# A graph network on one core: one table of sums instead of two, with every scattering add waiting for the landing of the one before

## The chip, the cores and the metric

The kernel runs on one core of a Trainium2 chip. The core has five engines: TensorE (PE, with its weight loads as PEld), VectorE (DVE), ScalarE (ACT), GpSimd (POOL) and SyncE (SP, which here only issues DMA transfers). Each has a queue of its own that it works through in order, and they meet at semaphores. DMA transfers are issued by SP and POOL, and add 16 to a semaphore when they have landed. The metric is the time of one execution in microseconds of device time; lower is better.

## The reference, cut to what matters

Two graph layers follow each other over 50000 nodes of 128 features and 50000 edges that are sorted by `dst`. The first is an attention over each node's incoming edges. The second, which the change touches, weighs the neighbours of each `src` node and sums them per node:

```python
row, col = (edge_index[0], edge_index[1])          # src, dst
h = jax.nn.relu(xc @ W1[:d] + xn @ W1[d:] + b1)    # xc = x[row], xn = x[col]
mask = jax.nn.sigmoid(h @ W2 + b2)[:, 0]
seg_sum = jax.ops.segment_sum(mask, row, num_segments=n)
w = mask / (seg_sum[row] + 1e-09)
agg = jax.ops.segment_sum(w[:, None] * xn, row, num_segments=n)
deg = jax.ops.segment_sum(jnp.ones_like(mask), row, num_segments=n)
out_emb = jnp.where((deg > 0)[:, None], 0.5 * x + 0.5 * agg, x)
return jax.nn.relu(out_emb @ Wl + bl)
```

`x` is the layer's normalized input, and the layer's result is added to what went in. The three sums per node (128 features, the mask, the count of edges) are the 130 columns of a row of `sums`.

## The kernel before

The program is a row of stages, each a block of five queues, with a barrier in between: constants, edges, `nodes_in` (normalizes and projects the nodes), `attention`, `joints`, `messages`, `nodes_out`. The order on each engine is that of its own code; nothing reorders it.

The edges lie on 128 partitions with 392 columns each, and the edge stages work in 28 chunks of 14 columns (`EC`, `ECHUNKS`) with two buffers. `edge_chunks` and the like write the first two chunks out one by one and run the others in a loop of two chunks per turn; POOL in `messages` writes out the first two and the last two, so that chunks 2 to 25 are in its loop.

`attention` also zeroes the tables of sums: SP writes `zeros` into 1792 rows of each table per chunk (L893), after the chunk's gathers (L858) have landed. POOL there issues 14 gathers and 14 scatters (L865) per chunk.

In `messages` POOL issues two sorts of indirect DMA, one per column of a chunk. `pick` (L1330) gathers 128 rows of `node_pairs` for the chunk two further on. `add` (L1336) scatters 128 rows of 130 numbers and adds them to `sums`, by the indices in `at_out` (tile `me_to`). Rows that share a `src` within one column were summed before by a matmul, so that within one add no row comes twice; but two adds may hit the same row, and must not be under way together on the same table. There are two tables, `sums[0]` for even columns and `sums[1]` for odd ones, each with a semaphore: an add waits for the landing of the add two before it. In the program adds and gathers take turns, `add(j)`, `pick(j+1)`, `add(j+1)`. Other engines wait for the adds too: DVE before it overwrites the indices of two chunks before (L1429), ACT before it overwrites their rows.

How POOL waits differs inside and outside a loop. A helper counts a semaphore up behind each wait whose value is not a constant:

```python
def wait_apart(eng, past, sem, value):
    wait_past(eng, sem, value)
    if not isinstance(value, int):
        eng.sem_inc(past, 1)
```

`nodes_out` works in 40 chunks of up to 1280 nodes (`NC` = 10 rows per partition), in seven buffers, with loads issued five chunks ahead. SP loads the chunk's rows of `sums[0]` into `total`, then the node rows into `x1` (tile `no_x`). POOL waits until the first has landed and issues a load of `sums[1]` that adds to `total` (L1579). DVE takes statistics of `x1` (L506), and in `scales`, part 1, waits for the sum (L1633); a matmul, a bias and a residual follow, and SP stores the result.

Of the kernel before, what the change touches and what calls it, by code (L numbers as in the profile page):

```python
# [792 lines left out]
def attention(nc, m, k, e, by_src, by_dst, pairs, h_rev, sums, joint):  # L793
# [58 lines left out]
    with nc.Block() as block:  # L852
# [28 lines left out]
        @block.sync  # L881
        def _(sp):

            wait_apart(sp, k.sp_past, set_up, 1)

            def chunk(c, b, turn):
                wait_apart(sp, k.sp_past, ready, c + 1)
                sp.dma_start(dst_rows[b][:, :, :], by_dst[:, bass.ds(c * EC, EC), :]).then_inc(streamed[b], 16)
                if not (isinstance(c, int) and c == 0):
                    store_h(c - 1, 1 - b)  # L890
                wait_apart(sp, k.sp_past, picked[b], PICKS * (turn + 1))
                for table in sums:
                    sp.dma_start(table[bass.ds(c * (P * EC), P * EC), :].rearrange("(p j) f -> p (j f)", p=P),  # L893
                                 zeros[:, :]).then_inc(zeroed, 16)

            def store_h(c, b):
                wait_apart(sp, k.sp_past, norm_done, NT * (c + 1))
                sp.dma_start(h_rev[:, bass.ds((ECHUNKS - 1 - c) * EC, EC), :], h_rows[b][:, :, :]).then_inc(h_out[b], 16)

            edge_chunks(sp, chunk)  # L900
            store_h(ECHUNKS - 1, 1)
            wait_apart(sp, k.sp_past, zeroed, 16 * 2 * ECHUNKS)
            for b in range(2):
                wait_apart(sp, k.sp_past, h_out[b], 16 * (ECHUNKS // 2))

# [359 lines left out]
def messages(nc, m, k, e, halves, h_rev, sums):  # L1265
# [34 lines left out]
    assert HF * SLOTS + EC <= 2 * 512  # L1300
    landed = m.sems("me_landed", 2)
    picked = m.sems("me_picked", 2)
    added = m.sems("me_added", 2)
    ready, set_up, ends_in, keep_in, scanned = (m.sem("me_indices"), m.sem("me_set_up"), m.sem("me_ends_in"),
                                                m.sem("me_keep_in"), m.sem("me_scanned"))
    turn_done, turn_kept, q_done, q_kept, r_done, r_kept = (m.sem("me_turn_done"), m.sem("me_turn_kept"), m.sem("me_q_done"),
# [2 lines left out]
        m.sem("me_step"), m.sem("me_dotted"), m.sem("me_masked"), m.sem("me_msg_done"), m.sem("me_to_done"),  # L1309
        m.sem("me_v_done"), m.sem("me_v_kept"), m.sem("me_out_free"))  # L1310
    STEPS = 3 + NT
    PER = EC // 2

    assert NT % 2 == 0

# [10 lines left out]
    with nc.Block() as block:  # L1326
        @block.gpsimd
        def _(pool):
            def pick(b, j):
                pool.indirect_dma_start(prod[b][:, j, :], None, halves[:, :],  # L1330
                                        bass.IndirectOffsetOnAxis(at_in[b][:, j:j + 1], 0)).then_inc(picked[b], 16)

            def add(c, b, j):

                wait_apart(pool, k.pool_past, added[j % 2], 16 * (PER * c + j // 2))
                pool.indirect_dma_start(sums[j % 2][:, :], bass.IndirectOffsetOnAxis(at_out[b][:, j:j + 1], 0),  # L1336
                                        out[b][:, j, :], None, compute_op=ALU.add).then_inc(added[j % 2], 16)

            def chunk(c, b, ahead=True):

                if ahead:
                    wait_apart(pool, k.pool_past, ready, c + 3)
                    pick(b, 0)
                wait_apart(pool, k.pool_past, v_kept, NV * c + NV)
                wait_apart(pool, k.pool_past, to_done, c + 1)
                for j in range(EC):
                    add(c, b, j)
                    if ahead and j + 1 < EC:
                        pick(b, j + 1)

            for b in range(2):
                wait_apart(pool, k.pool_past, ready, b + 1)
                for j in range(EC):
                    pick(b, j)
            chunk(0, 0)
            chunk(1, 1)
            with pool.Fori(1, ECHUNKS // 2 - 1) as t:
                chunk(2 * t, 0)
                chunk(2 * t + 1, 1)
            chunk(ECHUNKS - 2, 0, ahead=False)  # L1360
            chunk(ECHUNKS - 1, 1, ahead=False)
            for b in range(2):
                wait_apart(pool, k.pool_past, added[b], 16 * PER * ECHUNKS)

        @block.sync
        def _(sp):
# [7 lines left out]
        def _(v):  # L1374
# [25 lines left out]
            def chunk(c, b, turn, after=True):  # L1400
# [23 lines left out]
                    match(c + 1, 1 - b)  # L1424
                at(3)
                if not (isinstance(c, int) and c < 2):
                    for table in range(2):
                        v.wait_ge(added[table], 16 * PER * (c - 1))
                v.tensor_scalar(at_out[b][:, :], to_f[:, :], k.trash[:, :], None, op0=ALU.add).then_inc(to_done, 1)  # L1429
                v.wait_ge(picked[b], 16 * EC * (turn + 1))  # L1430
                z = prod[b]
# [21 lines left out]
        @block.scalar  # L1453
        def _(act):
            def spread(c, b, turn):
                act.wait_ge(landed[b], 16 * (turn + 1))
                wait_past(act, scanned, c)
                act.activation(ends[:, :, 1:SLOTS].rearrange("p f j -> p j f"), h_in[b][:, :, :], ACT.Copy).then_inc(ends_in, 1)
                act.activation(keep[:, :, 1:SLOTS], e.go_on_rev[:, bass.ds(c * EC, EC)].unsqueeze(1).to_broadcast([P, HF, EC]),
                               ACT.Copy).then_inc(keep_in, 1)  # L1460

            act.wait_ge(set_up, 1)
            spread(0, 0, 0)

            def chunk(c, b, turn, after=True):
                for g, (j, n) in enumerate(tgroups):
                    act.wait_ge(turn_done, NT * c + g + 1)
                    wait_past(act, q_done, NT * c + g - 1)
                    act.activation(turned[g % 2][:, 0:n, :], ps_t[:, 0:n * P].rearrange("p (j f) -> p j f", j=n),
                                   ACT.Copy).then_inc(turn_kept, 1)  # L1470
                if after:
                    spread(c + 1, 1 - b, turn + b)
                act.wait_ge(dotted, c + 1)
                wait_past(act, msg_done, c)
                act.activation(mask, logit[:, :], ACT.Sigmoid, bias=k.b2[:, :]).then_inc(masked, 1)  # L1475
                if not (isinstance(c, int) and c < 2):
                    for table in range(2):
                        act.wait_ge(added[table], 16 * PER * (c - 1))
                for g, (j, n) in enumerate(vgroups):
                    q = NV * c + g  # L1480
                    act.wait_ge(v_done, q + 1)
                    act.activation(out[b][:, j:j + n, :], ps_v[(NV * b + g) % 2][:, 0:n * AGG].rearrange("p (j f) -> p j f", j=n),
                                   ACT.Copy).then_inc(v_kept, 1)

            chunks_but_last(act, chunk)
# [48 lines left out]
def nodes_out(nc, m, k, pairs, sums, out):  # L1534
# [8 lines left out]
    ps_t = [m.ps(f"no_ps_t{i}") for i in range(2)]  # L1543
    ps_y = [m.ps(f"no_ps_y{i}") for i in range(2)]
    x_in = m.sems("no_x_landed", NB_OUT)
    half_in = m.sems("no_half_landed", NB_OUT)
    summed = m.sems("no_summed", NB_OUT)
    stored = m.sems("no_stored", NB_OUT)
    moments, varied, rooted, scaled, biased, norm_done = (m.sem("no_moments"), m.sem("no_varied"), m.sem("no_rooted"),
                                                          m.sem("no_scaled"), m.sem("no_biased"), m.sem("no_norm_done"))  # L1550
# [5 lines left out]
    with nc.Block() as block:  # L1556
        @block.sync
        def _(sp):
            def body(now, *ahead):
                coming = ahead[-1]  # L1560
                if coming:
                    p, n = coming.parts, coming.tiles
                    wait_apart(sp, k.sp_past, stored[coming.buf], 16 * coming.turn)
                    sp.dma_start(total[coming.buf][0:p, 0:n, :], coming.rows(sums[0], slice(0, AGG))).then_inc(half_in[coming.buf], 16)
                    sp.dma_start(x1[coming.buf][0:p, 0:n, :], coming.rows(pairs, slice(0, D))).then_inc(x_in[coming.buf], 16)
                if now:
                    wait_apart(sp, k.sp_past, res_done, now.c + 1)
                    sp.dma_start(now.rows(out, slice(0, D)), x1[now.buf][0:now.parts, 0:now.tiles, :]).then_inc(stored[now.buf], 16)

            node_chunks(sp, body, lead=NB_OUT - 2, buffers=NB_OUT)  # L1570
            for h in range(NB_OUT):
                wait_apart(sp, k.sp_past, stored[h], 16 * uses(h, NB_OUT))

        @block.gpsimd
        def _(pool):
            def body(coming):
                p, n = coming.parts, coming.tiles
                wait_apart(pool, k.pool_past, half_in[coming.buf], 16 * (coming.turn + 1))
                pool.dma_start(total[coming.buf][0:p, 0:n, :].rearrange("p j f -> p (j f)"),  # L1579
                               coming.rows(sums[1], slice(0, AGG)).rearrange("p j f -> p (j f)"),  # L1580
                               accum_op=ALU.add).then_inc(summed[coming.buf], 16)

            node_chunks(pool, body, lead=0, buffers=NB_OUT)

        @block.vector
        def _(v):
# [31 lines left out]
            def scales(ch, part):  # L1618
# [8 lines left out]
                elif part == 1:  # L1627
                    v.wait_ge(moments, 3 * ch.c + 2)
                    v.tensor_tensor(s[0:p, 3, 0:n], s[0:p, 1, 0:n], s[0:p, 1, 0:n], op=ALU.mult)
                    v.tensor_scalar(s[0:p, 2, 0:n], s[0:p, 2, 0:n], 1.0 / D, None, op0=ALU.mult).then_inc(moments, 1)  # L1630
                    v.wait_ge(summed[ch.buf], 16 * (ch.turn + 1))

                    v.tensor_scalar(s[0:p, 8, 0:n], a[0:p, 0:n, D], 1e-9, 2.0, op0=ALU.add, op1=ALU.mult)  # L1633
                    v.tensor_scalar(s[0:p, 11, 0:n], a[0:p, 0:n, D + 1], 1.0, -0.5, op0=ALU.min, op1=ALU.mult).then_inc(step, 1)  # L1634
# [115 lines left out]
def program(nc, x, src, dst, coeffs, lin_weight, lin_bias, att_src, att_dst, w1, b1, w2, b2, wl, bl, out):  # L1750
    def scratch(name, shape, dt=F32):
        return nc.dram_tensor(name, shape, dt, kind="Internal").ap()
# [2 lines left out]
    by_dst = scratch("by_dst", [P, T, XD])  # L1755
    pairs = scratch("node_pairs", [N, PAIR])
    h_rev = scratch("h_rev", [P, T, D])
    sums = [scratch(f"sums{i}", [P * T, AGG]) for i in range(2)]
    by_low, by_key = (scratch(name, [P * T, 2], I32) for name in ("edges_by_low", "edges_by_dst"))

    with ExitStack() as outer:
# [51 lines left out]
```

## Time and profile before

| | |
|---|---|
| median of 3 runs | 3337.15 us (3334.47 to 3337.5) |
| the profiled execution | 3333.7 us, its span 3332.1 us |
| busiest engines over the span | POOL 66%, DVE 61%, PE 39%, ACT 36% |
| adds in `messages` (L1336) | 392, mean 1589 ns on POOL |
| gathers in `messages` (L1330) | 392, mean 983 ns on POOL |
| accumulating loads in `nodes_out` (L1579) | 39 of 650.0 KB and one of 40.6 KB |

The span runs from the first to the last instruction on the core; the rest of the execution's time lies around it. A busy POOL in these stages is POOL writing the descriptors of a DMA; the transfer itself comes after that and shows as a wait of somebody else. In a timeline row the bracket gives how long the engine was idle before the instruction and what ended that; "issue" means that the engine waited for nothing that the profile shows.

### The profile page before, as it was taken

To read this page: it belongs to the slowest core of one execution; us is meant where nothing else is said; L and a number is where in the kernel's file an instruction comes from. 1 tells how busy PE (TensorE), PEld (TensorE's weight loads), DVE (VectorE), ACT (ScalarE), POOL (GpSimd) and SP (SyncE) were. 2 spreads that over 40 slices of the span, in tenths; PEclk is the share of its full clock that TensorE was granted. 3 is DMA by queue.
4 is the path that set the end of the run, shared out by engine and by line. 5 is a ranking of instruction groups with operands and counts; after the bars stand their busy time and mean duration, and the time that the engine had idled before them with its cause. 6 is when DMAs were issued, how large, how long until landed. Compare 5 with 4: busy or idle time off the path is not lost. (4 is left out here: it accounts for less than half of the span.)

```text
span 3332.1 us, 35181 instructions
## 1 busy us (share of the span) xinstructions
PE 1309.3 (39%) x7862; PEld 1193.9 (36%) x7862; DVE 2029.2 (61%) x6073; ACT 1203.6 (36%) x2743; POOL 2205.3 (66%) x2014
## 2 busy tenths in 40 slices
PE   0778888121112112211243333333233333217666
PEld 0778888121112112211133323332222333216555
DVE  3676776677776777677455444444434444339999
ACT  1777777233333333333222222112122221126665
POOL 3777775577777777777458888888888888830100
PEclk9888888556555655655556666665666666556677
DMA  2688887444544544454224333333333333379997
GB/s 74 244 304 315 296 313 301 163 158 161 168 147 158 172 157 151 157 176 145 83 84 70 64 63 63 53 64 64 64 63 63 63 55 50 40 174 282 288 294 217
DMA packets 272205, 501.53 MB, mean 151 GB/s; under 512 B 40748, under 2 KB 194742, under 8 KB 267156
## 3 DMA queue, kind: packets, MB, share of 16 engines
q1 hardware_dynamic: 153348, 338.24, 28.3%
q0 software_dynamic: 118800, 162.66, 24.8%
q8 instruction: 20, 0.33, 0.0%
q14 instruction: 37, 0.30, 0.0%
HBM read 234.58 MB, written 285.43 MB: 156 GB/s over the span
## 5 line engine op out<-in xcount | busy, mean ns | idle before, releaser
L1336 POOL DMA_INDIRECT sums<-me_out,me_to x392 | 622.8, 1589 | 129.2 <-issue 116.3
L865 POOL DMA_INDIRECT node_pairs<-at_out,put_at x392 | 412.3, 1052 | 145.6 <-issue 119.0
L858 POOL DMA_INDIRECT at_src<-by_src,src_at x392 | 374.0, 954 | 156.6 <-issue 109.1
L605 POOL DMA_INDIRECT dst_rows<-in_x_dram,in_dst_at x392 | 370.2, 944 | 148.3 <-issue 113.7
L1330 POOL DMA_INDIRECT me_prod<-node_pairs,me_at x392 | 385.5, 983 | 123.1 <-issue 117.4
L1060 PE MATMUL at_ps_t<-ident,at_h 128*128 128x128 f32 x392 | 102.4, 405 | 830.5 <-ACT at_h L1041 738.0
L1060 PEld LDWEIGHTS at_ps_t<-ident,at_h 128*128 128x128 f32 x392 | 72.3, 212 | 846.4 <-ACT at_h L1041 846.1
L1517 PE MATMUL me_ps_q<-w_dst,me_turned 128*128 128x128 f32 x784 | 142.0, 345 | 458.3 <-DVE me_prod L1435 458.3
L1517 PEld LDWEIGHTS me_ps_q<-w_dst,me_turned 128*128 128x128 f32 x784 | 130.7, 255 | 468.5 <-issue 465.5
L1429 DVE TENSOR_SCALAR me_to<-me_to_f,trash 128x14 int32<-128x14 f32 x28 | 6.6, 235 | 429.4 <-DMA sums<-me_out,me_to 429.4
L1387 DVE SCALAR_TENSOR_TENSOR me_same<-me_ps_r,me_keys,upto 128x128 f32<-128x128 f32 x392 | 115.2, 348 | 226.8 <-PE me_ps_r L1495 226.8
L1579 POOL DMA_DIRECT2D no_total<-sums x40 | 34.1, 852 | 324.2 <-DMA no_total<-sums 324.2
L1526 PE MATMUL me_ps_v<-me_msg,me_same 128*128 128x130 f32 x784 | 157.7, 388 | 201.5 <-DVE me_msg L1448 201.5
L1526 PEld LDWEIGHTS me_ps_v<-me_msg,me_same 128*128 128x128 f32 x784 | 151.5, 297 | 210.5 <-issue 180.1
L1723 PE MATMUL no_ps_y<-wl,no_turned 128*128 128x128 f32 (+1 forms) x782 | 180.4, 384 | 111.9 <-ACT no_turned L1682 85.8
L1723 PEld LDWEIGHTS no_ps_y<-wl,no_turned 128*128 128x128 f32 (+1 forms) x782 | 150.5, 277 | 147.9 <-ACT no_turned L1682 107.7
L1475 ACT ACTIVATE me_held<-me_logit,b 128x14 f32<-128x14 f32 x28 | 7.7, 275 | 518.0 <-DVE me_logit L1442 518.0
L764 PE MATMUL ps_a<-proj,turned 128*128 128x132 f32 (+1 forms) x782 | 174.9, 310 | 0.0
L765 PE MATMUL ps_b<-w_src,turned 128*128 128x128 f32 (+1 forms) x782 | 170.9, 305 | 0.0
L1014 DVE TENSOR_TENSOR at_out<-at_ps_p,b 128x512 f32<-128x512 f32 x112 | 67.3, 622 | 166.7 <-PE at_ps_p L1070 164.9
L715 ACT ACTIVATE src_rows<-pair_rows,small 128x128 f32<-128x128 f32 x391 | 167.0, 491 | 0.6 <-DVE small L656 0.6
L1694 ACT ACTIVATE no_mixed<-no_x,no_small 128x128 f32<-128x128 f32 x391 | 165.6, 485 | 1.0 <-DVE no_small L1650 1.0
(258 smaller groups left out, 4538.7 us busy)
## 6 DMA issues: line engine op xcount, KB each, us to landing
sums<-zeros SPq DMA_DIRECT2D x56, 910.0 KB, 5.6
node_pairs<-pair_rows SPq DMA_DIRECT2D x39, 1280.0 KB
at_dst<-by_dst SPq DMA_DIRECT2D x28, 924.0 KB, 8.9
by_src<-src_rows SPq DMA_DIRECT2D x39, 660.0 KB
by_dst<-dst_rows SPq DMA_DIRECT2D x39, 660.0 KB
no_total<-sums SPq DMA_DIRECT2D x39, 650.0 KB, 8.1
no_total<-sums POOLq DMA_DIRECT2D x39, 650.0 KB, 9.2
h_rev<-at_h SPq DMA_DIRECT2D x28, 896.0 KB, 3.8
```

Source lines behind the costliest of these rows:

```text
L605: pool.indirect_dma_start(dst_rows[coming.buf][:, j, 0:D], None, x[:, :], bass.IndirectOffsetOnAxis(dst_at[coming.buf][:, j:j + 1], 0)).th ...
L715: act.activation(src_rows[ch.buf][0:p, j, 0:D], pair_rows[ch.buf][0:p, j, 0:D], ACT.Relu, bias=s[0:p, 7, j:j + 1], scale=s[0:p, 6, j:j + 1])
L764: pe.matmul(ps_a[b][0:p, i * XT:(i + 1) * XT], turned[b][:, i, 0:p], k.proj[:, 0:XT], start=True, stop=True)
L765: ins = pe.matmul(ps_b[b][0:p, i * D:(i + 1) * D], turned[b][:, i, 0:p], k.w1_src[:, :], start=True, stop=True)
L858: pool.indirect_dma_start(src_rows[b][:, j, :], None, by_src[:, :], bass.IndirectOffsetOnAxis(src_at[b][:, j:j + 1], 0)).then_inc(picked[b ...
L865: pool.indirect_dma_start(pairs[:, :], bass.IndirectOffsetOnAxis(put_at[b][:, j:j + 1], 0), out_rows[b][:, j, :], None, bounds_check=N - 1 ...
L1060: ins = pe.transpose(ps_t[:, i * P:(i + 1) * P], h_rows[b][:, EC - 1 - (j + i), :], k.ident[:, :])
L1330: pool.indirect_dma_start(prod[b][:, j, :], None, halves[:, :], bass.IndirectOffsetOnAxis(at_in[b][:, j:j + 1], 0)).then_inc(picked[b], 16)
L1336: pool.indirect_dma_start(sums[j % 2][:, :], bass.IndirectOffsetOnAxis(at_out[b][:, j:j + 1], 0), out[b][:, j, :], None, compute_op=ALU.ad ...
L1517: ins = pe.matmul(ps_q[g % 2][:, i * D:(i + 1) * D], turned[g % 2][:, i, :], k.w1_dst[:, :], start=True, stop=True)
L1526: ins = pe.matmul(ps_v[(NV * b + g) % 2][:, i * AGG:(i + 1) * AGG], same[b][:, j + i, :], msg[:, j + i, :], start=True, stop=True)
L1723: ins = pe.matmul(y, turned[b][:, i, 0:p], k.wl[:, :], start=True, stop=True)
```

## The change

There is one table, `sums`, and one semaphore, `added`. Every add waits until all adds before it have landed. `attention` zeroes one table. `nodes_out` loads `total` once, and POOL has no part in it.

```diff
@@ attention, SP
-                for table in sums:
-                    sp.dma_start(table[bass.ds(c * (P * EC), P * EC), :].rearrange("(p j) f -> p (j f)", p=P),
-                                 zeros[:, :]).then_inc(zeroed, 16)
+                sp.dma_start(sums[bass.ds(c * (P * EC), P * EC), :].rearrange("(p j) f -> p (j f)", p=P),
+                             zeros[:, :]).then_inc(zeroed, 16)
@@ messages, POOL
-                wait_apart(pool, k.pool_past, added[j % 2], 16 * (PER * c + j // 2))
-                pool.indirect_dma_start(sums[j % 2][:, :], bass.IndirectOffsetOnAxis(at_out[b][:, j:j + 1], 0),
-                                        out[b][:, j, :], None, compute_op=ALU.add).then_inc(added[j % 2], 16)
+                wait_apart(pool, k.pool_past, added, 16 * (EC * c + j))
+                pool.indirect_dma_start(sums[:, :], bass.IndirectOffsetOnAxis(at_out[b][:, j:j + 1], 0),
+                                        out[b][:, j, :], None, compute_op=ALU.add).then_inc(added, 16)
@@ messages, DVE (and ACT likewise)
-                    for table in range(2):
-                        v.wait_ge(added[table], 16 * PER * (c - 1))
+                    v.wait_ge(added, 16 * EC * (c - 1))
@@ nodes_out, SP
-                    sp.dma_start(total[coming.buf][0:p, 0:n, :], coming.rows(sums[0], slice(0, AGG))).then_inc(half_in[coming.buf], 16)
+                    sp.dma_start(total[coming.buf][0:p, 0:n, :], coming.rows(sums, slice(0, AGG))).then_inc(sum_in[coming.buf], 16)
@@ nodes_out, POOL
-        @block.gpsimd
-        def _(pool):
-            def body(coming):
-                p, n = coming.parts, coming.tiles
-                wait_apart(pool, k.pool_past, half_in[coming.buf], 16 * (coming.turn + 1))
-                pool.dma_start(total[coming.buf][0:p, 0:n, :].rearrange("p j f -> p (j f)"),
-                               coming.rows(sums[1], slice(0, AGG)).rearrange("p j f -> p (j f)"),
-                               accum_op=ALU.add).then_inc(summed[coming.buf], 16)
-
-            node_chunks(pool, body, lead=0, buffers=NB_OUT)
@@ nodes_out, DVE, scales part 1
-                    v.wait_ge(summed[ch.buf], 16 * (ch.turn + 1))
+                    v.wait_ge(sum_in[ch.buf], 16 * (ch.turn + 1))
```

On POOL, in the loop of `messages`, this stands now for the first columns of a chunk (a row is line, operation, out<-in, what it waits for; an ISA row is register arithmetic or a wait of its own):

```order
L1336 DMA sums0<-me_out0,me_to0 50176x130 [waits me_added0]
L1330 DMA me_prod0<-node_pairs,me_at0 128x128
L1336 DMA sums1<-me_out0,me_to0 50176x130 [waits me_added1]
L1330 DMA me_prod0<-node_pairs,me_at0 128x128
L71 ISA
```

And of the changed program, at the same place:

```order
L1334 DMA sums<-me_out0,me_to0 50176x130 [waits me_added]
L1328 DMA me_prod0<-node_pairs,me_at0 128x128
L71 ISA
L1334 DMA sums<-me_out0,me_to0 50176x130 [waits me_added]
L1328 DMA me_prod0<-node_pairs,me_at0 128x128
L71 ISA
```

Adds and gathers keep their places; the waits are all on one semaphore, and the arithmetic for the wait's value, which stood ahead of every other add, stands ahead of each.

On POOL at the end of `messages` and in `nodes_out`, before:

```order
L1326 UNCONDITIONAL_BRANCH [waits me_added1,me_added0]
L1574 UNCONDITIONAL_BRANCH [waits barrier_Pool_Activation_PE_DVE_SP_gather]
L1579 DMA no_total0<-sums1 128x1300 [waits no_half_landed0]
L1579 DMA no_total1<-sums1 128x1300 [waits no_half_landed1]
L1579 DMA no_total2<-sums1 128x1300 [waits no_half_landed2]
```

Of the changed program, on POOL at the same place, and there the queue ends:

```order
L1334 DMA sums<-me_out0,me_to0 50176x130 [waits me_added,me_to_done,me_v_kept]
L1334 DMA sums<-me_out0,me_to0 50176x130 [waits me_added] x13
L1334 DMA sums<-me_out1,me_to1 50176x130 [waits me_added,me_to_done,me_v_kept]
L1334 DMA sums<-me_out1,me_to1 50176x130 [waits me_added] x13
L1324 UNCONDITIONAL_BRANCH [waits me_added]
```

Behind the last 28 adds, which have no gathers between them before and after, POOL has no instruction left in the program.

## Rows read from the trace of the kernel before

**Rows 1.** The page, section 1: busy us (share of the span) x instructions.

```profile
PE 1309.3 (39%) x7862; PEld 1193.9 (36%) x7862; DVE 2029.2 (61%) x6073; ACT 1203.6 (36%) x2743; POOL 2205.3 (66%) x2014
```

**Rows 2.** Window, one chunk: stretch, us, busy us (count) by engine, clock, DMA, GB/s.

```profile
2000.00:2044.60 44.60, 15.40 (x84) 13.83 (x84) 19.35 (x48) 8.74 (x12) 36.07 (x29) 0.61 0.39 62
```

**Rows 3.** Timeline, POOL: start us, us, line, op, tiles, count, [idle <-releaser].

```profile
2000.85 1.59 POOL L1336 DMA_INDIRECT sums<-me_out,me_to  x1 [0.30 <-issue]
2002.75 0.98 POOL L1330 DMA_INDIRECT me_prod<-node_pairs,me_at  x1 [0.30 <-issue]
2004.03 1.59 POOL L1336 DMA_INDIRECT sums<-me_out,me_to  x1 [0.30 <-issue]
```

**Rows 4.** Timeline of POOL: the first and the last add.

```profile
1732.38 1.62 POOL L1336 DMA_INDIRECT sums<-me_out,me_to  x1 [8.89 <-ACT me_out L1482]
...
2942.45 1.55 POOL L1336 DMA_INDIRECT sums<-me_out,me_to  x1 [0.30 <-DMA sums<-me_out,me_to]
```

**Rows 5.** Timeline, POOL and DVE; line 1429's waits: total us, times.

```profile
2220.56 1.59 POOL L1336 DMA_INDIRECT sums<-me_out,me_to  x1 [0.30 <-issue]
...
2224.00 0.23 DVE L1429 TENSOR_SCALAR me_to<-me_to_f,trash 128x14 int32<-128x14 f32 x1 [16.39 <-DMA sums<-me_out,me_to]
...
  DMA sums<-me_out,me_to: 429.4, 26
```

**Rows 6.** Timeline, POOL's tail; POOL's waits: total us, times, longest.

```profile
2936.83 1.55 POOL L1336 DMA_INDIRECT sums<-me_out,me_to  x1 [0.30 <-issue]
...
2940.59 1.55 POOL L1336 DMA_INDIRECT sums<-me_out,me_to  x1 [0.35 <-DMA sums<-me_out,me_to]
...
POOL sums L1336 <- DMA sums<-me_out,me_to: 4.0, 13, 0.4
```

**Rows 7.** Timeline, ACT, DVE, POOL; line 605's waits: total us, times.

```profile
1731.25 0.85 ACT L1482 ACTIVATE me_out<-me_ps_v 128x390 f32<-128x390 f32 x2 [0.80 <-PE me_ps_v L1526]
...
642.49 0.69 DVE L1014 TENSOR_TENSOR at_out<-at_ps_p,b 128x512 f32<-128x512 f32 x1 [3.96 <-PE at_ps_p L1070]
...
644.14 1.03 POOL L865 DMA_INDIRECT node_pairs<-at_out,put_at  x1 [13.37 <-DVE at_out L1014]
...
177.78 0.94 POOL L605 DMA_INDIRECT dst_rows<-in_x_dram,in_dst_at  x1 [0.74 <-DMA by_dst<-dst_rows]
...
  DMA by_dst<-dst_rows: 23.5, 23
```

**Rows 8.** Timeline of POOL and SP's queue; then line 1369's loads.

```profile
1987.89 1.59 POOL L1336 DMA_INDIRECT sums<-me_out,me_to  x1 [0.30 <-issue]
...
1994.49 1.59 POOL L1336 DMA_INDIRECT sums<-me_out,me_to  x1 [0.54 <-issue]
...
1988.63 0.33 SPq L1369 DMA_DIRECT2D me_h<-h_rev  x1
...
DMA to landing us min/median/max: 4.4/4.5/5.8
```

**Rows 9.** Windows of `nodes_out`, columns as in rows 2: one, and the sum.

```profile
3000.00:3040.00 40.00, 30.14 (x132) 25.79 (x132) 38.30 (x163) 25.06 (x68) 4.17 (x5) 0.59 0.97 276
...
sum 381.00, PE 238.40 PEld 201.50 DVE 347.10 ACT 219.04 POOL 34.09; mean PE 26.49 PEld 22.39 DVE 38.57 ACT 24.34 POOL 3.79
```

**Rows 10.** Timeline of DVE at the start of `nodes_out`.

```profile
2967.06 0.17 DVE L1633 TENSOR_SCALAR no_small<-no_total 128x10 f32<-128x10 f32 x1 [4.79 <-DMA no_total<-sums]
...
2981.32 0.17 DVE L1633 TENSOR_SCALAR no_small<-no_total 128x10 f32<-128x10 f32 x1 [3.58 <-DMA no_total<-sums]
```

**Rows 11.** Page, DMA issues (KB, us to landing); timeline, SP's queue, POOL.

```profile
sums<-zeros SPq DMA_DIRECT2D x56, 910.0 KB, 5.6
...
792.20 0.81 SPq L893 DMA_DIRECT2D sums<-zeros  x2
...
806.14 1.91 POOL L865 DMA_INDIRECT node_pairs<-at_out,put_at  x1 [0.30 <-issue]
```

**Rows 12.** Line 1330, the gathers of `messages`.

```profile
DMA to landing us min/median/max: 2.4/2.6/5.4
```

More of the change, by code:

```diff
@@ L901, in _ @@
             store_h(ECHUNKS - 1, 1)
-            wait_apart(sp, k.sp_past, zeroed, 16 * 2 * ECHUNKS)
+            wait_apart(sp, k.sp_past, zeroed, 16 * ECHUNKS)
             for b in range(2):
@@ L1302, in messages @@
     picked = m.sems("me_picked", 2)
-    added = m.sems("me_added", 2)
+    added = m.sem("me_added")
     ready, set_up, ends_in, keep_in, scanned = (m.sem("me_indices"), m.sem("me_set_up"), m.sem("me_ends_in"),
@@ L1311, in messages @@
     STEPS = 3 + NT
-    PER = EC // 2
     assert NT % 2 == 0
@@ L1361, in _ @@
             chunk(ECHUNKS - 1, 1, ahead=False)
-            for b in range(2):
-                wait_apart(pool, k.pool_past, added[b], 16 * PER * ECHUNKS)
+            wait_apart(pool, k.pool_past, added, 16 * EC * ECHUNKS)
         @block.sync
@@ L1476, in chunk @@
                 if not (isinstance(c, int) and c < 2):
-                    for table in range(2):
-                        act.wait_ge(added[table], 16 * PER * (c - 1))
+                    act.wait_ge(added, 16 * EC * (c - 1))
                 for g, (j, n) in enumerate(vgroups):
@@ L1545, in nodes_out @@
     x_in = m.sems("no_x_landed", NB_OUT)
-    half_in = m.sems("no_half_landed", NB_OUT)
-    summed = m.sems("no_summed", NB_OUT)
+    sum_in = m.sems("no_sum_landed", NB_OUT)
     stored = m.sems("no_stored", NB_OUT)
@@ L1757, in program @@
     h_rev = scratch("h_rev", [P, T, D])
-    sums = [scratch(f"sums{i}", [P * T, AGG]) for i in range(2)]
+    sums = scratch("sums", [P * T, AGG])
     by_low, by_key = (scratch(name, [P * T, 2], I32) for name in ("edges_by_low", "edges_by_dst"))
```

## The prediction

> **What bounds the kernel now.** I read the page's busy line first, then the stages that the change touches by windows, then their rows in order of time. The page [rows 1] has POOL at 66% of the span, more than any other engine. In `messages` one chunk's length [rows 2] has POOL busy for 36.1 of 44.6 us, DVE for 19.4, PE for 15.4, ACT for 8.7. The rest of POOL is the fixed 0.30 us between two of its DMA instructions: in time [rows 3] an add (1.59), 0.30, a gather (0.98), 0.30, and the next add, so that adds start 3.18 us apart, and what ended the idle is "issue", not a landing. POOL's issuing alone paces this stage. It runs from the first add at 1732.38 to the last at 2942.45 [rows 4], 1210.1 us for 391 steps. 363 of them have a gather in between; in the last 28 (chunks 26 and 27, nothing left to gather) the adds follow each other about 1.86 us apart, 1.55 and the gap [rows 6].
>
> `nodes_out` afterwards is another case: DVE is busy for 38.3 of 40 us [rows 9], while the DMA share is 0.97 there, and POOL only issues the accumulating loads.
>
> **The wait in `messages`.** Today add j waits for add j-2, issued 6.4 us earlier (3.7 in the tail); afterwards it waits for add j-1. So I need two numbers: how long an add takes from its start on POOL to its landing, and how long POOL takes from there to its next start.
>
> *Landing.* DVE's `me_to` (L1429) waits for the last add of the chunk two before; 26 times the landing ended that wait [rows 5]. The add starts at 2220.56 and DVE at 2224.00, 3.44 later, with DVE's own start in it. The tail says the same: the add at 2940.59 waited for that of 2936.83, and its idle of 0.35 began at 2940.24, 3.41 after the awaited add's start; 13 waits for an add were ended by a landing inside such an idle [rows 6], of the 28 of the tail, and the others a little before it. I take 3.39, with 3.33 and 3.46 as ends. That is over the 3.18 between two adds: the gather no longer covers it.
>
> *Hand-over, outside the loop.* The first add waited for ACT [rows 4, 7]: L1482 ends at 1731.25 + 0.85 = 1732.10, POOL starts at 1732.38: 0.28. Here the wait's value is a constant.
>
> *Hand-over, in the loop.* In POOL's loop (chunks 2 to 25) the value comes from a register and `wait_apart` adds a count behind the wait, so the wait is an instruction of its own ahead of the DMA. This trace has no add that shows the price cleanly, but neighbours [rows 7]: the scatter L865, in such a loop, starts at 644.14 where DVE's L1014 ended at 642.49 + 0.69 = 643.18, 0.96 later (its form also sets a register for the bounds). The gathers of L605 in their loop: of their 23 waits that a landing ended, none in the loop left an idle under 0.74 (that of 177.78), though the floor between two DMA instructions is 0.30; with a hand-over of 0.28 some should lie between. Ends 0.74 and 0.96 (0.28 is a rival's); I take the middle, 0.84, since an add is nearer to L605 in form but a longer instruction.
>
> Steps in the loop: 24 chunks x 14 = 336 at 3.39 + 0.84 = 4.23 us: 1421. Outside: 391 - 336 = 55 at 3.39 + 0.28 = 3.67: 202. The register arithmetic for the wait's value, now ahead of every add, runs while the sequencer would wait anyway; if it came behind the landing it would be inside the ends above.
>
> *Loads beside it.* Once per chunk `h_rev` is loaded (28 loads, landing after 4.4 to 5.8 us). The add at 1987.89 had such a load issued 0.74 behind it (1988.63), and the add that waited for it started at 1994.49, idle 0.54: 6.60 later, less 0.84 a landing of 5.76, 2.37 more than usual [rows 8]. Today two steps of slack (6.4 us) hide nearly all of this; with one add in flight it is paid. Ends 0 and 2.4 per load; I take 1.6 (a load of 4.5 us always meets an add, though not always from its start): 28 x 1.6 = 45.
>
> Sum of the stage: 1421 + 202 + 45 = 1668, less 1210: **+458 us**. Nothing else becomes late: what stands behind the waiting add on POOL is a gather for two chunks ahead, and DVE, which waits for it and for the adds, has 16 us idle per chunk before L1429 [rows 5]; a chunk grows to 14 x 4.23 + 1.6 = 61 us for everybody, and DVE's idle to about 32.
>
> **The weighed rule.** Rows 5 say 3.4 us for landing. The Trainium skill, DMA: Bandwidth & Descriptors, section Anatomy of one DMA — SWDGE (gpsimd) path, gives such a transfer about 2.0 us plus its bytes over 436e3 per us, which for 128 rows of 520 bytes is an estimate of 2.15 us. By that figure of the Trainium skill the wait in the loop would cost nothing, since 2.15 + 0.84 is under 3.18, and the tail 28 x (2.15 + 0.28 - 1.86) = 16 us; the trace differs, with 3.44 in rows 5.
>
> **The node update.** The 40 accumulating loads go, and with them a step in the chain from the loads to `scales`. In the steady part DVE has under 2 us idle in 40 [rows 9], so fewer bytes buy nothing there. At the start they do [rows 10]: DVE has its statistics of chunk 0 and then idles 4.79 us for `no_total`, and 3.58 us two chunks on. The plain load of `sums` is issued ahead of `no_x`, for which DVE waits before its statistics, so it should have landed by then. 4.79 + 3.58 = 8.4, and a little for `no_x` itself, which travels beside the same loads: **-9 us**; ends 0 (the waits move to `no_x`) and -34 (the stage's 381.0 less DVE's 347.1 busy).
>
> **One table less to zero.** 28 of the 56 writes of 910 KB go. No instruction waits for them but SP, far ahead of its need, and POOL paces `attention`. Some of POOL's scatters there are long, as that at 806.14 with 1.91 us beside 1.03 in rows 7; but it starts 13.9 us behind the issue of its chunk's zeros (792.20), which land in 5.6 [rows 11]. So 0, with 28 x (1.91 - 1.03) = -25 as the end.
>
> Total: +458 - 9 = +449. The profiled execution took 3333.7 us (span 3332.1), which gives 3783; the median of the runs, 3337.15, is 3.5 above it: **3785 us**.
>
> **Rivals.**
> - *The hand-over is 0.28 in the loop as well* (the sequencer has the next DMA ready behind its wait). For: the first add, rows 7. Against: L605's gap between 0.30 and 0.74, and L865's 0.96. 391 x 3.67 = 1435, + 45 - 1210 - 9 = +261: 3598. Chance 0.09.
> - *Everything at its upper end:* 0.96, 3.46, and two adds hit per load at 2.4: 336 x 4.42 + 55 x 3.74 + 134 = 1825, less 1210 and 9: +606, 3943. For: rows 7 (L865), rows 8. Against: a load of 4.5 us over steps of 4.2. Chance 0.06.
> - *Adds land like gathers.* Gathers on the same queue land 2.4 to 2.6 us from their start [rows 12]. At 2.6: 336 x (2.6 + 0.84 - 3.18) = 87, tail 28 x (2.6 + 0.28 - 1.86) = 29, less 9: +107, 3444. By the Trainium skill's figure above it would be +16 - 9, 3344. Against: rows 5 and 6, which are adds. Chance 0.03.
> - *The other side: the add's semaphore is full when its issue ends* (1.59 us), so no wait ever binds, in the loop (it decides from a landing of 3.18 - 0.84 = 2.34 down) nor in the tail (from 1.86 - 0.28 = 1.58 down), and only the node update's -9 is left: 3328. For: in rows 3 "issue" ended the idles before adds, no landing. Against: DVE's 16.39 us idle, ended 3.44 behind an add. Chance 0.02.
>
> **How the numbers follow.** The forecast's case holds 0.80. Its ends: hand-over -34/+40, landing -23/+27 (391 x 0.06 and 0.07), loads -45/+21, node update -25/+9, zeros -25/0; all low would be 3633, all high 3882, but they are independent: 3700 to 3860. That leaves the rivals out, 2 in 10. 0.2% (6.7 us) is about what a measurement of this kernel can tell from no change. Faster 0.02 (the other side), same 0.01 (a landing near 2.3), slower 0.97.
>
> **What would show it.** Adds in the loop 4.15 to 4.35 us apart, with about 1.3 us idle before each that the landing ended, and idle 0.30 before gathers; 3.6 to 3.8 apart in the first two and last two chunks; one step per chunk 1 to 2.4 us longer, beside a load of `h_rev`; DVE's wait at `me_to` about 32 us per chunk; first to last add near 1668; `attention` of the same length; `nodes_out` shorter by about 9, all of it in its first 30 us. I am wrong if steps in the loop are 3.7 apart (hand-over), or under 3.5 (landing), or if `nodes_out` falls by 30 (then transfers paced it, not DVE).

## The result and the profile after

| | before | after |
|---|---|---|
| median of 4 runs beside each other | 3337.32 us (3334.47 to 3340.61) | 3794.26 us (3791.79 to 3796.43) |
| ratio, 95% interval | | 1.1369 [1.1349, 1.1388] |
| the profiled execution, its span | 3333.7, 3332.1 us | 3791.79, 3790.1 us |
| first to last add of `messages` | 1210.1 us | 1671.5 us |
| last add to the end | 389.6 us | 379.2 us |
| start of the first add | 1732.38 us | 1739.40 us |

The changed kernel is slower by 457 us. In the profiled executions the difference of the spans, 458.0, is +461.4 in `messages`, -10.4 behind it and +7.0 ahead of it.

The page's busy line of the changed kernel, which answers to [rows 1]: POOL's busy time fell by only 29 us (the 40 accumulating loads had taken 34), but its share fell from 66% to 57%, since the span grew round it.

```profile
PE 1319.2 (35%) x7862; PEld 1202.9 (32%) x7862; DVE 2030.1 (54%) x6073; ACT 1204.9 (32%) x2743; POOL 2175.9 (57%) x1974
```

POOL's timeline inside the loop of `messages` of the changed kernel, with the load of `h_rev` (start us, us, engine, line, operation, tiles, count, idle before and its releaser), which answers to [rows 3] and [rows 8]:

```profile
1995.87 1.59 POOL L1334 DMA_INDIRECT sums<-me_out,me_to  x1 [1.34 <-DMA sums<-me_out,me_to]
1997.76 0.99 POOL L1328 DMA_INDIRECT me_prod<-node_pairs,me_at  x1 [0.30 <-issue]
2000.00 1.59 POOL L1334 DMA_INDIRECT sums<-me_out,me_to  x1 [1.25 <-DMA sums<-me_out,me_to]
2001.89 0.98 POOL L1328 DMA_INDIRECT me_prod<-node_pairs,me_at  x1 [0.30 <-issue]
2007.23 1.59 POOL L1334 DMA_INDIRECT sums<-me_out,me_to  x1 [4.36 <-DMA sums<-me_out,me_to]
...
2011.41 1.59 POOL L1334 DMA_INDIRECT sums<-me_out,me_to  x1 [1.30 <-DMA sums<-me_out,me_to]
2013.30 0.99 POOL L1328 DMA_INDIRECT me_prod<-node_pairs,me_at  x1 [0.30 <-issue]
2016.28 1.59 POOL L1334 DMA_INDIRECT sums<-me_out,me_to  x1 [1.99 <-issue]
...
2001.28 0.33 SPq L1366 DMA_DIRECT2D me_h<-h_rev  x1
```

Ahead of the gathers the idle is 0.30 as before. Ahead of the adds it was 0.30 and nobody's fault ("issue"); now it is 1.25 to 1.34, and the landing of the add before ended it. One step is long: from 2000.00 to 2007.23, around the load that SP issued at 2001.28. Another one, from 2011.41 to 2016.28, has "issue" behind its idle of 1.99: the landing came 1.54 ahead of the add's start, where 0.84 is usual.

The same line over the whole stage (duration min/median/max in ns and first and last start; then idle by what ended it, and the landing), and the waits of DVE's `me_to`, which answer to [rows 4] to [rows 6]:

```profile
L1334 POOL DMA_INDIRECT sums<-me_out,me_to x392: 1552/1588/1826, 1739.4 to 3410.9; - x196
  DMA sums<-me_out,me_to: 542.0, 373
  DVE me_to L1425: 840.5, 26
DMA to landing us min/median/max: 3.3/3.4/6.4
```

373 of 391 waits are now put down to a landing, and 13 more ("issue" in the profile) came after one with a longer hand-over. DVE's wait rose to 840.5 / 26 = 32.3 us per chunk; it costs nothing, since POOL is what the stage waits for.

Finally `nodes_out`: DVE's rows at its start, for [rows 10], and one window, for [rows 9].

```profile
3426.55 2.03 DVE L506 BATCH_NORM_STATS2 no_stats<-no_x 128x6 f32<-128x128 f32 x10 [104.02 <-DMA no_x<-node_pairs]
...
3429.16 0.17 DVE L1616 TENSOR_SCALAR no_small<-no_total 128x10 f32<-128x10 f32 x1
...
3430.62 2.03 DVE L506 BATCH_NORM_STATS2 no_stats<-no_x 128x6 f32<-128x128 f32 x10 [0.15 <-DMA no_x<-node_pairs]
```

```profile
3480.00:3520.00 40.00, 26.12 (x131) 21.63 (x130) 38.54 (x169) 22.96 (x63) 0.00 (x0) 0.71 0.69 221
```

The line that waited 4.79 and 3.58 us for the sum (L1633, now L1616) follows its forerunner without idle. The DMA share fell from 0.97 to 0.69, and DVE is about as busy as before, 38.54 of 40 us against 38.30.

### The profile page after: what moved, and what is told of

Read it like the earlier page. It is cut to its first block and busy times, and to the rows that moved or that the text cites. A ratio compares the mean times of both kernels' runs of the same rounds, so it can differ in the third digit from the quotient of the medians.

```text
span 3790.1 us, 35107 instructions
## 1 busy us (share of the span) xinstructions
PE 1319.2 (35%) x7862; PEld 1202.9 (32%) x7862; DVE 2030.1 (54%) x6073; ACT 1204.9 (32%) x2743; POOL 2175.9 (57%) x1974
## 5 line engine op out<-in xcount | busy, mean ns | idle before, releaser
L865 POOL DMA_INDIRECT node_pairs<-at_out,put_at x392 | 413.3, 1054 | 145.6 <-issue 118.6
L1425 DVE TENSOR_SCALAR me_to<-me_to_f,trash 128x14 int32<-128x14 f32 x28 | 6.6, 234 | 840.5 <-DMA sums<-me_out,me_to 840.5
L1040 ACT ACTIVATE at_h<-at_out,at_small 128x128 f32<-128x128 f32 x392 | 153.8, 479 | 27.1 <-DVE at_small L993 27.1
```

The lines of the kernel that those rows point to most:

```text
L865: pool.indirect_dma_start(pairs[:, :], bass.IndirectOffsetOnAxis(put_at[b][:, j:j + 1], 0), out_rows[b][:, j, :], None, bounds_check=N - 1 ...
```

## The experiments

The question is which part of the change the 461 us belong to, what the two numbers of a step (landing and hand-over) hang on, and whether the 10 us of the node update can be had alone.

**The wait alone.** Two tables, two zeroings and the accumulating loads stay; only the adds wait for each other.

```diff
-                wait_apart(pool, k.pool_past, added[j % 2], 16 * (PER * c + j // 2))
+                wait_apart(pool, k.pool_past, added, 16 * (EC * c + j))
```

> Two tables as before, and the accumulating loads of the node update as before; only the wait is changed: one semaphore, and each add waits for the landing of the one before. Theory (the whole loss is this wait: landing 3.38 us and hand-over 0.27 outside the loop, 0.84 in it, plus one collision per load): first to last add 1671 us as in the changed kernel, steps of 4.22 in the loop, nothing gained in the node update, about 3798 us. Rival (a part comes from adds that follow each other into one table): steps shorter than 4.22, under 3780 us. On the side: in the changed kernel the first add came 7 us later than before, after stages that do not touch it; with two tables it should come at 1732 if that belongs to the placing of the tables, and anywhere from 1730 to 1740 if it is scatter between executions.

Measured: 3808.76 us (3805.78 to 3820.12), ratio 1.1416 [1.1398, 1.1434]. From the first to the last add 1679.9 us, 8.4 more than in the changed kernel; a step in the loop has a median of 4.235 us, the landing 3.398.

```profile
2016.40 1.59 POOL L1336 DMA_INDIRECT sums<-me_out,me_to  x1 [1.26 <-DMA sums<-me_out,me_to]
2018.29 0.98 POOL L1330 DMA_INDIRECT me_prod<-node_pairs,me_at  x1 [0.30 <-issue]
2020.65 1.59 POOL L1336 DMA_INDIRECT sums<-me_out,me_to  x1 [1.38 <-DMA sums<-me_out,me_to]
```

So the wait is the whole loss, and that two adds in a row go to one table has no share in it that can be seen: the changed kernel, when it ran once more (below), took 1679.9 us from its first to its last add as well. The stage behind it takes 390.5 us, as before.

**The node update alone.** The kernel before, without the accumulating loads; the sums of the second table are left out of the result.

```diff
-                pool.dma_start(total[coming.buf][0:p, 0:n, :].rearrange("p j f -> p (j f)"),
-                               coming.rows(sums[1], slice(0, AGG)).rearrange("p j f -> p (j f)"),
-                               accum_op=ALU.add).then_inc(summed[coming.buf], 16)
-                    v.wait_ge(summed[ch.buf], 16 * (ch.turn + 1))
+                    v.wait_ge(half_in[ch.buf], 16 * (ch.turn + 1))
```

> The kernel before without the accumulating loads in the node update: the sums of the second table are left out. Theory (DVE paces the node update, the loads cost only at its start): about 10 us less, 3327 us, DVE without an idle for no_total. Rival (transfers pace it, their share of time was near 1): up to 34 us less, 3303 us.

Measured: 3329.86 us (3328.04 to 3333.21), ratio 0.997 [0.9958, 0.9983], 9.7 us less; from the last add to the end 379.6 us instead of 389.6. A window of its steady part:

```profile
3000.00:3040.00 40.00, 26.17 (x134) 22.14 (x134) 38.61 (x169) 25.09 (x68) 0.00 (x0) 0.72 0.69 222
```

With the DMA share at 0.69 DVE does about as much work per window as with 0.97 (38.61 against 38.30 [rows 9]), and from the sixth chunk's statistics to the last chunk's the stage takes 309.6 us, before 309.8. DVE paces this stage, and the gain is the idle at its start.

**The hand-over: loop or instruction.** Inside POOL's loop the wait's value comes from a register, and the helper makes the wait an instruction of its own with a count behind it. Two kernels take these apart. In the first the loop is written out, so that each value is a constant and the wait sits in the DMA instruction:

```diff
-            with pool.Fori(1, ECHUNKS // 2 - 1) as t:
+            for t in range(1, ECHUNKS // 2 - 1):
```

> The changed kernel with POOL's loop in the messages stage written out, so that every wait of an add is for a constant. Theory (the longer hand-over belongs to the wait being an instruction of its own in the loop): steps of 3.66 us everywhere, 336 x 0.56 = 188 us less, 3606 us. Rival (the hand-over is 0.84 wherever the program is long, as its instructions must be brought in): 3700 to 3794 us.

Measured: 3606.04 us (3597.17 to 3612.56), ratio 1.0789 [1.0772, 1.0805]. One step of its timeline:

```profile
2000.49 1.59 POOL L1334 DMA_INDIRECT sums<-me_out,me_to  x1 [0.75 <-DMA sums<-me_out,me_to]
2002.38 0.98 POOL L1328 DMA_INDIRECT me_prod<-node_pairs,me_at  x1 [0.30 <-issue]
2004.20 1.59 POOL L1334 DMA_INDIRECT sums<-me_out,me_to  x1 [0.83 <-DMA sums<-me_out,me_to]
```

Steps of 3.684 (median), a landing of 3.406 as before, and 0.268 from there to the next add's start. The first add of a chunk, which waits for three semaphores instead of one, keeps 0.82, though no count stands there. In the second kernel the loop is written out as well, but the count stays behind each add's wait:

```diff
-                wait_apart(pool, k.pool_past, added, 16 * (EC * c + j))
+                wait_past(pool, added, 16 * (EC * c + j))
+                pool.sem_inc(k.pool_past, 1)
```

> The same written-out program, with the count of a semaphore behind each add's wait, as the loop has it, but for constants. If the separate instruction (wait and count together) makes the hand-over long: steps of 4.22 us again, about 3794 us or, with the first two and last two chunks counted too, 3794 + 55 x 0.56 = 3825 us. If the value in a register makes it: 3606 us as written out without the count.

Measured: 3836.99 us (3835.27 to 3837.36), ratio 1.1487 [1.147, 1.1505].

```profile
2001.08 1.59 POOL L1335 DMA_INDIRECT sums<-me_out,me_to  x1 [1.35 <-DMA sums<-me_out,me_to]
2002.97 0.98 POOL L1328 DMA_INDIRECT me_prod<-node_pairs,me_at  x1 [0.30 <-issue]
2005.29 1.59 POOL L1335 DMA_INDIRECT sums<-me_out,me_to  x1 [1.34 <-DMA sums<-me_out,me_to]
```

The hand-over is 0.83 here in the chunks of the former loop and in the first two, 0.79 in the last two (medians), with constants and without a loop. So the hand-over is long without a loop and without a register, where the wait and a count stand ahead of the DMA as instructions of their own. Which of the two it is was not taken apart; the first adds of the chunks, with several waits and no count, suggest that the count isn't needed.

**The loads beside it.** The changed kernel, with the loads of `h_rev` in SP's loop (26 of the 28) cut to one column of 14. 24 loads are issued while adds run, all of them in that loop.

```diff
-                sp.dma_start(h_in[b][:, :, :], h_rev[:, bass.ds(c * EC, EC), :]).then_inc(landed[b], 16)
+                if isinstance(c, int):
+                    sp.dma_start(h_in[b][:, :, :], h_rev[:, bass.ds(c * EC, EC), :]).then_inc(landed[b], 16)
+                else:
+                    sp.dma_start(h_in[b][:, 0:1, :], h_rev[:, bass.ds(c * EC, 1), :]).then_inc(landed[b], 16)
```

> The changed kernel, with each load of h_rev in the loop of messages cut to the first of its 14 columns; the other 13 columns of the tile keep what an earlier chunk left there, so the messages are computed from other numbers. Theory (the long step of each chunk is an add whose transfer shares the DMA engines with that load of about 900 KB): in the changed kernel's trace the 24 steps of the loop from the column-8 or column-9 add average 1.49 us above the median step; they fall to the median of 4.22, so 24 x 1.49 = 36 us go, 3758. Where the long hand-over at column 10 (1.5 instead of 0.84, in about half of the chunks, together 8 us) belongs to the load as well, 3750. Rival (the delay belongs to something else of the chunk's beginning, say DVE or ACT writing beside it, or the landing's order in the queue): the long step stays, 3794.

Measured: 3732.19 us (3726.67 to 3734.07), ratio 1.1196 [1.1171, 1.122]. That is 62 us under the changed kernel's 3794.26, more than either theory had, but the two times were not taken side by side, and the 28 adds of the tail, which no load meets in either kernel, were closer together too (3.576 us against 3.628). So both kernels ran once more, side by side.

> The changed kernel once more, as the measure for the next kernel in the same session: with small loads the ratio to before was 1.1196 and the whole chain of adds was shorter, also the 28 adds of the tail (3.576 instead of 3.628 us apart), beside which no load runs in either kernel. Theory (that shift, 0.05 us per add and some 21 us in all, is the session's): here the adds of the tail lie 3.58 apart as well, and 3794 - 21 = 3773. Rival (the loads slow every add, the tail's by what they leave behind): 3794 again, 3.63 apart.

> The changed kernel with the loads of h_rev in the loop cut to one column of 14, once more, beside the changed kernel in one session. Theory (the loads cost their collisions alone): 36 us less than the changed kernel beside it. Rival (they also slow the adds that they do not meet): 60 us less.

Measured: the changed kernel 3802.21 us (3797.28 to 3807.01), ratio 1.1387 [1.1368, 1.1406]; with small loads 3764.15 us (3758.92 to 3764.48), ratio 1.1273 [1.1254, 1.1291]. The tail's steps were 3.621 and 3.632, equal. The theory of the repeated run (3.58 and 3773) fell, as the tail did not come closer. But the tail of the kernel with small loads, at 3.576 the first time, lay at the same distance beside it, so the shift had nothing to do with the loads: that kernel took 3732 us once and 3764 the other time, with landings of 3.33 and 3.39 (medians). Where this comes from is open. Side by side the loads cost 38 us, 1.59 for each of the 24, as the theory had it (36) and not the rival (60). The landing with small loads, all 392 adds:

```profile
DMA to landing us min/median/max: 3.3/3.4/3.7
```

Its longest landing is 3.7 where it was 6.4. The long hand-over (idle of 2 us, put down to no landing) is still there, in the step that starts at 2001.96:

```profile
2001.96 1.59 POOL L1334 DMA_INDIRECT sums<-me_out,me_to  x1 [1.37 <-DMA sums<-me_out,me_to]
2003.85 0.99 POOL L1328 DMA_INDIRECT me_prod<-node_pairs,me_at  x1 [0.30 <-issue]
2006.87 1.59 POOL L1334 DMA_INDIRECT sums<-me_out,me_to  x1 [2.04 <-issue]
```

**The landing: what of it is the addition.** The changed kernel with scatters that overwrite; the accumulation is left out.

```diff
-                                        out[b][:, j, :], None, compute_op=ALU.add).then_inc(added, 16)
+                                        out[b][:, j, :], None).then_inc(added, 16)
```

> The changed kernel, with a scatter that overwrites instead of adding; the accumulation is left out, the waits stay. Theory (the landing is the writing of the descriptors, 1.59 us for an add, and a rest of 1.8 us for the transfer and its semaphore, whatever the operation): a scatter without an operation takes about 1.0 us on POOL, the landing 2.8, the step in the loop 2.8 + 0.84 = 3.64 and outside 3.07, so 391 x 0.59 = 231 us go, 3563. Rival one (reading the old row for the addition is a part of the rest as well): the landing falls to that of the gathers, 2.5, so 391 x 0.88 = 344 us go, 3450. Rival two (the landing doesn't depend on the operation): 4.22 and 3794.

Measured: 3372.84 us (3369.02 to 3377.7), ratio 1.0126 [1.0104, 1.0148]; both theories fell short of it.

```profile
2006.85 0.98 POOL L1334 DMA_INDIRECT sums<-me_out,me_to  x1 [0.91 <-DMA sums<-me_out,me_to]
2008.14 0.97 POOL L1328 DMA_INDIRECT me_prod<-node_pairs,me_at  x1 [0.30 <-issue]
2010.03 0.98 POOL L1334 DMA_INDIRECT sums<-me_out,me_to  x1 [0.92 <-DMA sums<-me_out,me_to]
...
DMA to landing us min/median/max: 2.3/2.3/4.4
```

The scatter is issued in 0.985 us and lands after 2.323; the add in 1.588 and 3.383. Of the 1.06 us between them 0.60 is the issue and 0.46 lies behind it. Against the adds measured beside this kernel, those of the first run with small loads (3.325), it is 1.00 and 0.40. A step in the loop is 2.323 + 0.848 = 3.17, by chance that of the kernel before.

**The landing: rows or bytes.** The changed kernel with adds of 65 numbers a row instead of 130; half of each message is left out, and the rows lie elsewhere in the table.

```diff
-                pool.indirect_dma_start(sums[:, :], bass.IndirectOffsetOnAxis(at_out[b][:, j:j + 1], 0),
-                                        out[b][:, j, :], None, compute_op=ALU.add).then_inc(added, 16)
+                pool.indirect_dma_start(sums[:, :].rearrange("r (h f) -> (r h) f", h=2), bass.IndirectOffsetOnAxis(at_out[b][:, j:j + 1], 0),
+                                        out[b][:, j, 0:AGG // 2], None, compute_op=ALU.add).then_inc(added, 16)
```

> The changed kernel with adds of 65 numbers a row instead of 130, as many rows, into the table seen as rows of half the length; the other half of each row is left out, and the sums lie elsewhere. Theory (the 1.06 us that an add's landing takes beyond the 2.32 us of a plain scatter belong to its 128 rows, each read and written, not to their bytes): the landing stays at 3.38, 3794. Rival (the bytes that are read and added set it): half of the 1.06 goes, the landing is 2.85 and a step in the loop 3.69, 391 x 0.53 = 207 us less, 3587.

Measured: 3709.59 us (3706.3 to 3715.85), ratio 1.1112 [1.1094, 1.1131], 93 us under the changed kernel beside it. The issue stays at 1.588 us; the landing (median, in the loop) is 3.239 against 3.403, so half of the bytes are 0.16 us: 391 x 0.16 = 64 us, and the rest is shorter steps beside the loads (all 24 delay the adds by 12 us here and by 43 in the changed kernel). Both answers are off in size. Nearer in the landing is the theory: half of the bytes took 0.16 us of it, where the rival had 0.53.

```profile
DMA to landing us min/median/max: 3.1/3.2/5.6
```

**Two tables without accumulating loads.** The second experiment left a sum out. Here it is made: SP loads the node rows first, then both tables into tiles of their own, and POOL adds them.

```diff
-                pool.dma_start(total[coming.buf][0:p, 0:n, :].rearrange("p j f -> p (j f)"),
-                               coming.rows(sums[1], slice(0, AGG)).rearrange("p j f -> p (j f)"),
-                               accum_op=ALU.add).then_inc(summed[coming.buf], 16)
+                t = total[coming.buf][0:p, 0:n, :]
+                pool.tensor_tensor(t, t, half[coming.buf][0:p, 0:n, :], op=ALU.add).then_inc(summed[coming.buf], 1)
```

> The kernel before, two tables and two adds under way, with the accumulating loads of the node update replaced by plain ones: SP loads the node rows first, then the rows of each table into a tile of its own, and POOL adds the two tiles. Theory (of the changed kernel's gain in the node update all comes from DVE no longer idling for the sum at the stage's start; POOL is free there): the stage is about 10 us shorter, as with one table, and messages stays at 1210, so 3337 - 10 = 3327, and both kernels are beaten. Rival (the extra bytes, or POOL's additions beside DVE's work, slow DVE, which is busy for 38.3 of 40 us): each per cent on DVE's 347 us of work costs 3.5 us, so 3337 or more.

Measured: 3370.03 us (3368.05 to 3375.58), ratio 1.011 [1.009, 1.0131]. `messages` is as before (1209.5 us), but from the last add to the end it takes 431.0 us instead of 389.6. DVE's costliest line there, in the kernel before (busy us, mean ns):

```profile
L1598 DVE SCALAR_TENSOR_TENSOR no_mixed<-no_total,no_small,no_mixed 128x128 f32<-128x128 f32 x391 | 114.7, 342 | 0.0
```

The same line in this kernel, POOL's additions, and an excerpt of the timeline of both engines:

```profile
L1599 DVE SCALAR_TENSOR_TENSOR no_mixed<-no_total,no_small,no_mixed 128x128 f32<-128x128 f32 x391 | 147.0, 421 | 0.0
...
2965.86 2.92 POOL L1582 TENSOR_TENSOR no_total<-no_total,no_half 128x1300 f32<-128x1300 f32 x1 [2.15 <-DMA no_half<-sums]
...
2967.04 1.78 DVE L1625 TENSOR_TENSOR no_small<-no_stats 128x10 f32<-128x10 f32 x1
2968.74 0.16 DVE L1626 TENSOR_TENSOR no_small<-no_stats 128x10 f32<-128x10 f32 x1
...
2975.99 2.96 POOL L1582 TENSOR_TENSOR no_total<-no_total,no_half 128x1300 f32<-128x1300 f32 x1 [2.11 <-DMA no_half<-sums]
2975.84 3.53 DVE L1599 SCALAR_TENSOR_TENSOR no_mixed<-no_total,no_small,no_mixed 128x128 f32<-128x128 f32 x3
```

An operation of DVE on 10 elements takes 1.78 us instead of 0.16 and ends 0.04 behind POOL's addition (2968.78); three of L1599 take 3.53 instead of 0.86. DVE's work from the last add on rose from 347.1 to 391.6 us, and the stage with it: the rival was right. The Trainium skill, SBUF — State Buffer, section Who interferes with whom, says that a DVE instruction with both inputs in SBUF contends with a GpSimd instruction that reads SBUF, and that the second to come waits. The trace agrees: the statistics (L506), with one input, keep their 277 ns in both kernels. No kernel run here that makes the whole sum is faster than the kernel before.

## Why the prediction was right, and where not

- **The wait becomes the bound, and it is POOL's chain of adds.** Right: the wait alone gives the whole loss (+469 us with the accumulating loads kept; in the change +461 in the stage and -10 behind it).
- **Landing 3.39.** Measured 3.383 (median), the chain's largest number, read from the one place of the trace before where somebody waited for a last add [rows 5]. The Trainium skill, DMA: Bandwidth & Descriptors, section Anatomy of one DMA — SWDGE (gpsimd) path, puts such a DMA at about 2.0 us and its bytes over 436e3 per us, an estimate of 2.15 us here. The plain scatter's 2.32 is near that estimate; the add's 3.383 is not, so the trace disagrees. The rival "adds land like gathers" took an add for a transfer without the addition.
- **Hand-over 0.84 in the loop and 0.28 outside.** Measured 0.836 and 0.267. The ground given, that the wait is an instruction of its own, holds with a correction: the value needn't come from a register, the hand-over is as long with constants (0.83). The size was luck in part: the middle between two other sorts of DMA (0.74 and 0.96) came within 0.01. The rival that a hand-over of 0.28 holds in the loop as well gave 3598; the kernel with written-out values, which makes that rival's condition true, took 3606.
- **Loop and outside.** 336 x 4.22 = 1419 for a predicted 1421; 55 steps at 3.63 to 3.65, 200 for 202.
- **Loads, 45 us.** The price of one was right, the number wrong: 24 loads, not 28, are issued while adds run, as four come ahead of the first add. In the changed kernel's trace the adds that they meet land 1.67 us late on average, 40 us in all; the runs with small loads give 38. What lies above the median steps is 1671.5 - 1419 - 200 = 52, and beside these 40 it has a term that the prediction did not have: 13 hand-overs in the loop are longer, 11 of them 1.54 instead of 0.84, once in 28 adds (the rows at 2016.28 and 2006.87), and two in the loop's first turn, 1.86 and 2.18, together 10 us. That 45 comes near to both together is luck.
- **Stage: 1668 predicted, 1671.5 measured.** Two slips of 1 us stand in the prediction's sums: 3783 and 3.5 are 3786, not 3785, and the loads' upper end is 28 x 0.8 = 22, not 21.
- **Node update -9.** Measured -10.4, and -9.7 by itself, at the start alone: it is all there by the fourth chunk's statistics, 29.9 us behind the last add instead of 40.9. Neither end (0, -34) came near.
- **Zeroing 0.** From the first gather of `attention` to its last scatter 1050.0 us before, 1050.4 after, and the scatters' mean is 1052 and 1054 ns.
- **Missed: the 7 us ahead of the stage.** The first add starts later, and so does the first gather of `attention` (600.9 instead of 594.7), ahead of anything that the change touches. Over the profiles of this study the first add starts between 1729.2 and 1740.5 us, early and late in kernels of one table (1729.2 and 1740.5) and of two (1732.4 and 1740.4), so nothing shows it to be the change's. Without it the spans would differ by 451, where 449 was predicted.

What stays open is why one hand-over in 28 is longer. It is no matter of the loop (the written-out kernel with counts has it at the same adds) nor of the loads. In the written-out kernel without counts the same adds have 0.45 instead of 0.27, so its size hangs on what stands ahead of the DMA, but its rhythm doesn't. With plain scatters it comes once in 42.

## What to carry to other kernels

The price of a new wait can be read before it is made: look for anybody who already waits for the last of such transfers, take the time from the transfer's start on its engine to there, and add what the engine needs from the landing to its next start; where that sum is over the present distance of two starts, the difference is paid each time. Keep two such chains in flight rather than one, and where a chain is needed, let the wait sit in the DMA instruction itself: here that alone was worth some 190 us (3794 with the wait ahead of it, 3606 with the wait in it). A gain that sits in a stage's first chunks (10 us here) is not to be multiplied by the number of chunks.

## What the runs showed of the hardware

- An accumulating scatter of 128 rows of 520 bytes takes 1.59 us to issue and 3.38 to land, a plain one 0.985 and 2.32. Half the row length takes 0.16 us off the add's landing and nothing off its issue.
- From a landing to the next DMA's start POOL needs 0.27 us where the wait is in the DMA instruction, 0.83 where the wait and a count stand ahead of it, and 0.82 where the DMA waits for three semaphores.
- One load of 896 KB delays the landing of the add that it meets by 1.6 to 1.7 us on average, between 0.2 and 3.0.
- A POOL addition in SBUF holds up DVE's operations with two inputs in SBUF: one that met it took 1.78 us instead of 0.16, and 40 additions of 3.25 us lengthened DVE's work by 44.5 us.
